# A batched attention and mixture-of-experts layer: stacks stored per head of a pair, division on GpSimd, the gate's softmax by four groups, the residual added by TensorE

## The chip, the cores and the metric

The kernel runs on one core of a Trainium2 chip. The metric is the device time of one execution in microseconds, lower is better. All times and busy shares are of that one core.

## The reference, cut to what matters

Batch 64, sequence 128, width 256, 16 heads of width 16, 8 experts of inner width 1024.

```python
def xattn(x, y, mask, Wq, bq, Wk, bk, Wv, bv, Wo, bo):      # y: context, 64 x 128 x 256
    q, k, v = x @ Wq.T + bq, y @ Wk.T + bk, y @ Wv.T + bv     # split into 16 heads of 16
    score = einsum('bqhd,bkhd->bhqk', q, k) / 4 + (1 - mask) * -1e9
    out = einsum('bhqk,bkhd->bqhd', softmax(score), v)
    return out.reshape(B, Sq, D) @ Wo.T + bo

def ffn(x, gate_w, w_gate, w_up, w_down):                    # expert-choice routing, 32 rows per expert
    affinity = softmax(x @ gate_w.T).transpose(0, 2, 1)
    gating, idx = top_k(affinity, 32)
    ...                                                      # silu(x_in @ w_gate) * (x_in @ w_up) @ w_down
    return zeros_like(x).at[bidx, idx].add(gating[..., None] * x_e)

x = x + tanh(g_xattn) * xattn(layernorm(x), ctx, mask, ...)
x = x + tanh(g_ffn) * ffn(layernorm(x), ...)
```

## The kernel before, in words

The program has two large stages: `attention` and then `moe`. The change lies in `attention`, which also computes the gate's softmax that `moe` ranks by.

`attention` works on 16 groups of four sequences (`G`, `GB`). A group has 16 units (`U`), a unit being four heads of one sequence. The order of the work is written out by hand: `slots` walks rounds r = -1 to 18 and in each round 16 slots s = 0 to 15, and every engine has a `step(r, s, n)` that says what it does in that slot. Slot n of the whole list is unit n. In a slot, TensorE multiplies scores for unit n+1, transposes the probabilities of unit n-2 and multiplies unit n-4 by v, and then does one job of the table `JOBS` (lines 230 to 232). VectorE masks the scores of unit n and takes the row minimum of the negated scores (line 573), and subtracts the float16 high part from the transposed probabilities (line 582). ScalarE takes the exponentials (line 501) and the high part (line 509). Each engine executes its own list strictly in order; semaphores tie the lists together.

A round r holds the projections k (slots 2, 3), q (4, 5) and v (8, 11) of group r, the transposes `xnT` of its normalised input (0, 1), and for group r-2 the transposes `oT` of the attention output `on` (6, 7), the output projection `wo` (9, 10), and the transposes `xlnT` of the second layer norm (14, 15). The gate's logits `lg` of group r-3 are in slot 12. ScalarE and VectorE read a job's PSUM bank one slot after it.

Float32 precision of q and k is kept by splitting each into a high and a low float32r part (`qx`, `kx`, index x = 0 and 1). The scores need them stacked on the partitions of `qs` and `kb` as three blocks of 16 rows (`STACK`: high, low, high for q, high, high, low for k). The stacking goes through scratch tensors in DRAM: SyncE stores `qx` and `kx` (line 311, four stores of 128 partitions per group) and reads them back with `spread_half` (lines 272 to 283), one read for each head parity e, block n and tensor, so 12 reads for each half of a group, each of which writes 16 partitions. `spread_half(g, 0)` is issued in slot 9 of round g, `spread_half(g, 1)` in slot 0 of round g+1. Everything SyncE issues goes through one queue in this order. Slot 0: `x_in`, `yT`, then `spread_half`. Slot 1: the mask. Slot 3: the residual `x_res`. Slots 4 and 5: the stores of k. Slots 6 and 7: those of q. Slot 9: `spread_half`. Slot 12: the store of `x2`. Slot 14: the store of `xln`, which waits for GpSimd's second normalisation.

VectorE's `outputs(p)` (lines 584 to 599), every second slot, takes two units: the reciprocal of the row sums, the sum of the three value parts, and the product `on` (line 598). In `read`, kind "wo", it computes `x2` = projection x tanh(g) + `x_res` (line 635) and starts the second layer norm. The gate's softmax for each group is two operations in slot 13 (lines 645, 646), an exponential on ScalarE (line 545) and four operations in slot 15 (lines 653 to 656). GpSimd's `step` (line 348): slot 2 turns the mask into `far` and waits for the mask's load; slot 5 adds the bias to `x_res`; slot 7 normalises the next input; slots 10 and 13 split v; slot 12 normalises `x2` into `xln`.

Of the kernel before, what the change touches and what calls it, by code (L numbers as in the profile page):

```python
# [30 lines left out]
P = 128  # L31
# [115 lines left out]
def attention(nc, c, a, x2_dram, xln_dram, q_dram, k_dram):  # L147
# [3 lines left out]
    with ExitStack() as ctx:  # L151
# [31 lines left out]
        rinv = r_.sb("rinv", [P, 2, 8], F32)  # L183
        osum = r_.sb("osum", [P, 2, 8, DH], F32)
# [5 lines left out]
        lg = r_.sb("lg", [P, GB, E], F32)  # L190
        lgx = r_.sb("lgx", [P, GB, E], F32)
        lmax = r_.sb("lmax", [P, GB], F32)
        lsum = r_.sb("lsum", [P, GB], F32)
# [20 lines left out]
        oT_full, oT_out, wo_full, x2_ready, xlnT_full, xlnT_out, lg_full, lgx_ready, lg_out, soft_link = (  # L214
            r_.sem(n) for n in ("oT_full", "oT_out", "wo_full", "x2_ready", "xlnT_full", "xlnT_out", "lg_full", "lgx_ready",
# [8 lines left out]
        heads_v = {"q": q_dram.rearrange("g x c (j e d) t -> g x e d (c j) t", e=2, d=DH),  # L224
                   "k": k_dram.rearrange("g x c (j e d) t -> g x e d (c j) t", e=2, d=DH)}
# [16 lines left out]
        def released(kind, g, i):  # L242

            sem = {"xnT": xnT_out, "k": k_split, "q": q_split, "oT": oT_out, "v": v32_ready, "wo": x2_ready, "lg": lgx_ready,
                   "xlnT": xlnT_out}[kind]
            return (sem, g + 1) if kind == "lg" else (sem, g * 2 + i + 1)
# [15 lines left out]
        def _(sp):  # L262
# [9 lines left out]
            def spread_half(g, half):  # L272
                sp.wait_ge(q_stored, 32 * (g + 1))
                sp.wait_ge(k_stored, 32 * (g + 1))
                if g:
                    sp.wait_ge(score_full, (g - 1) * U + (half + 1) * U // 2)
                t = slice(half * 2 * S, (half + 1) * 2 * S)
                for e in range(2):
                    for n in range(3):
                        rows = slice(e * 64 + n * DH, e * 64 + (n + 1) * DH)  # L280
                        sp.dma_start(raw(qs[half][rows]).rearrange("d c j t -> d (c j) t"), heads_v["q"][g % 2, STACK["q"][n], e][:, :, t]).then_inc(spread[half], 16)
                        sp.dma_start(raw(kb[half][rows, :, :, e, :]).rearrange("d c j t -> d (c j) t"), heads_v["k"][g % 2, STACK["k"][n], e][:, :, t]
                                     ).then_inc(spread[half], 16)

            def step(r, s, n):
# [14 lines left out]
                if s == 3 and 0 <= r - 2 < G:  # L300
                    if r > 2:
                        sp.wait_ge(x2_ready, (r - 2) * 2)
                    sp.dma_start(x_res[:], x_v[r - 2]).then_inc(xres_loaded, 16)
                for name, at, dram, tile, split, stored in (("k", 4, k_dram, kx, k_split, k_stored), ("q", 6, q_dram, qx, q_split, q_stored)):
                    if s in (at, at + 1) and 0 <= r < G:
                        i = s - at
                        if r >= 2:
                            for half in range(2):
                                sp.wait_ge(spread[half], 16 * 12 * (r - 1))
                        sp.wait_ge(split, r * 2 + i + 1)  # L310
                        sp.dma_start(dram[r % 2, :, i].rearrange("x p t -> p x t"), raw(tile[:, i])).then_inc(stored, 16)
# [15 lines left out]
        def _(pool):  # L327
# [19 lines left out]

            def step(r, s, n):
                if s == 2 and 0 <= r < G:
# [36 lines left out]
        def _(pe):  # L386
            pe.wait_ge(w_ready, 1)
# [4 lines left out]
            def scores(u):  # L392
                g, b, m = u // U, u % U // UB, u % UB
                half, ch, t = b // 2, m // 2, slice((b % 2) * S, (b % 2 + 1) * S)
                if u % (U // 2) == 0:
                    pe.wait_ge(spread[half], 16 * 12 * (g + 1))
# [40 lines left out]
            def rows(out, name, src, n, full):  # L437
                for b in range(2):
                    t = slice((2 * n + b) * S, (2 * n + b + 1) * S)
                    for ch in range(DC):  # L440
                        end = nc.tensor.matmul(out[:, b * D:(b + 1) * D], src[:, ch, t], w[name][:, ch, :], start=(ch == 0), stop=(ch == DC - 1))
                end.then_inc(full, 1)

            def job(kind, g, i):
# [45 lines left out]
        def _(act):  # L490
            act.wait_ge(w_loaded, 64)
            nc.scalar.activation(w["q"][:], w["q"][:], ACT.Copy, scale=-0.25).then_inc(w_ready, 1)
            act.wait_ge(const_loaded, 80)
# [17 lines left out]
            def read(kind, g, i):  # L511
# [6 lines left out]
                if kind == "k":  # L518
                    act.wait_ge(k_full, g * 2 + i + 1)
                    if g:  # L520
                        act.wait_ge(k_stored, 32 * g)
                    nc.scalar.activation(kx[:, i, 0, :], ps[:], ACT.Identity, bias=bqk[:, 1, i:i + 1]).then_inc(khi_ready, 1)
                if kind == "q":
                    act.wait_ge(q_full, g * 2 + i + 1)
                    if g:
                        act.wait_ge(q_stored, 32 * g)
# [6 lines left out]
                if kind == "v":  # L533
# [3 lines left out]
                    nc.scalar.activation(v32[:, i].rearrange("p b d -> p (b d)"), ps[:], ACT.Copy).then_inc(v32_ready, 1)  # L537
                if kind == "xlnT":
# [4 lines left out]
                if kind == "lg":  # L543
                    act.wait_ge(lgx_ready, g + 1)
                    nc.scalar.activation(lgx[:], lg[:], ACT.Exp).then_inc(lg_out, 1)

            def step(r, s, n):
# [4 lines left out]
                if 0 <= n < NU:  # L552
                    exps(n)

# [3 lines left out]
        def _(dve):  # L558
# [25 lines left out]
            def outputs(p):  # L584

                g, b, half = p // 8, p % 8 // 2, p % 2
# [5 lines left out]
                nc.vector.tensor_reduce(osum[:, half], o[:, :, 0:3 * DH].rearrange("p h (n d) -> p h d n", d=DH),  # L592
                                        AXX, ALU.add).then_inc(o_read, 1)
# [25 lines left out]
            def read(kind, g, i):  # L619
# [9 lines left out]
                if kind == "wo":  # L629
                    dve.wait_ge(wo_full, g * 2 + i + 1)  # L630
                    dve.wait_ge(xres_biased, (g + 1) * GB)
                    if g and i == 0:
                        dve.wait_ge(x2_stored, g * 16)
                        dve.wait_ge(xln_ready, g * GB)
                    nc.vector.scalar_tensor_tensor(
                        out=x2[:, 2 * i:2 * i + 2, :], in0=ps[:].rearrange("p (b d) -> p b d", b=2), scalar=c["tg"][:, 0:1],
                        in1=x_res[:, 2 * i:2 * i + 2, :], op0=ALU.mult, op1=ALU.add).then_inc(x2_ready, 1)
                    if i:
                        dve.wait_ge(x2_ready, (g + 1) * 2)
                        norm(x2, 1, norm_at[1, g], stats2_ready)  # L640
                if kind == "lg":
                    chain = Chain(dve, soft_link, g * 5)
                    dve.wait_ge(lg_full, g + 1)
                    l3 = ps[:, 0:GB * E].rearrange("p (b e) -> p b e", e=E)
                    chain.link(nc.vector.tensor_reduce(lmax[:], l3, AXX, ALU.max))
                    nc.vector.tensor_tensor(lg[:], l3, lmax[:].unsqueeze(2).to_broadcast([P, GB, E]),
                                            ALU.subtract).then_inc(lgx_ready, 1)

            def softmax_end(g):
                chain = Chain(dve, soft_link, g * 5)  # L650
# [673 lines left out]
```

## Time and profile before

| | before |
|---|---|
| time, median of three runs (range) | 2048.59 us (2046.27 to 2051.76) |
| the profiled execution's own time | 2047.52 us |
| its span | 2045.8 us |
| busy over the span: PE, VectorE, ScalarE, GpSimd | 88%, 75%, 52%, 28% |
| mean granted TensorE clock | 0.931 |

PE is TensorE's matmul stream, PEld its weight loads, DVE is VectorE, ACT is ScalarE, POOL is GpSimd, SP is SyncE, and SPq is SyncE's issuing of DMAs. The page's overview in 40 slices of 51 us shows two regimes. In the first 16 slices the DMA engines are busy nine tenths and more and VectorE eight to nine tenths; that is `attention`. From about 812 us on TensorE is busy nine tenths in every slice while DMA and ScalarE are at a half; that is `moe`. The chain that ended last runs almost wholly through `moe`; the page does not follow it back into `attention`, so the limit of that stage has to be read from windows and timelines of it.

### The profile page before, as it was taken

The page shows a single profiled execution, that of the slowest core. Times are in us where ns is not written, and L with a number is a line of the kernel's source. Part 1 is how long each engine was busy: PE and PEld are TensorE (multiplying, and loading weights), DVE is VectorE, ACT ScalarE, POOL GpSimd, SP SyncE. Part 2 cuts the span into 40 slices and gives each one's busy share as a digit, 9 for nine tenths or more (in the row PEclk, how much of TensorE's full clock was granted, in tenths as well). Part 3 has the DMA queues.
Part 4 walks back from the last instruction along what each step waited for, and adds up shares of the span by engine and source line. Part 5 has one row for each costly group of instructions (what it writes and reads, how often), then busy time and mean ns, then how long its engine had stood idle before and what let it go on. Part 6 is the DMA issues. An engine that isn't in the chain of part 4 may idle for free.

```text
span 2045.8 us, 36636 instructions
## 1 busy us (share of the span) xinstructions
PE 1808.4 (88%) x11912; PEld 1552.9 (76%) x11912; DVE 1536.8 (75%) x4747; ACT 1058.7 (52%) x2212; POOL 582.9 (28%) x647
## 2 busy tenths in 40 slices
PE   2588888988888885389999999999999999999994
PEld 1477676766676674378888888888888888888884
DVE  2699888898998885467776787776888766777654
ACT  1587777777777772434443445443444433444322
POOL 5344454555444533222120211211121110111000
PEclk9788989898889986689999999999999999999996
DMA  4999999999999972435353545535465443545315
GB/s 125 157 182 180 174 203 165 177 170 174 193 175 174 194 95 92 161 131 173 118 191 104 186 164 184 193 126 173 138 234 190 156 138 118 207 140 195 96 59 180
DMA packets 230124, 326.55 MB, mean 160 GB/s; under 512 B 17840, under 2 KB 182832, under 8 KB 227888
## 3 DMA queue, kind: packets, MB, share of 16 engines
q1 hardware_dynamic: 229936, 324.22, 64.7%
q8 instruction: 97, 1.59, 0.4%
q14 instruction: 91, 0.75, 0.2%
HBM read 231.88 MB, written 92.27 MB: 158 GB/s over the span
## 4 chain that ended last, share of the span: by engine, by line
PE 56%; DMA 1%; SPq 1%; POOL 1%; DVE 1%; ACT 0%; issue 0%; DVEq 0%; ACTq 0%
PE e_y L940 6%; PE e_y L939 6%; PE e_y L938 6%; PE e_g L921 6%; PE e_g L922 6%; PE e_g L923 6%; PE e_u L921 6%; PE e_u L923 6%; PE e_u L922 6%; PE e_beside L958 2%; PE e_beside L980 2%; POOL e_xlo L1113 1%; SPq L861 0%; PE e_beside L965 0%; DMA y<-e_cy 0%
## 5 line engine op out<-in xcount | busy, mean ns | idle before, releaser
L1086 ACT ACTIVATE e_hh<-e_g 128x512 f32<-128x512 f32 x256 | 153.1, 598 | 533.7 <-PE e_g L923 533.7
L501 ACT ACTIVATE a_prob<-a_negs,a_negmax 128x128 f32<-128x128 f32 x1024 | 326.2, 391 | 135.0 <-DVE a_negmax L573 133.2
L1263 DVE TENSOR_TENSOR e_hh<-e_u,e_hh 128x512 f32<-128x512 f32 x256 | 176.8, 691 | 288.3 <-PE e_u L923 287.5
L1107 POOL TENSOR_TENSOR e_xr<-e_xf,e_xr 128x256 fp32r<-128x256 f32 x128 | 108.8, 879 | 645.3 <-ACT e_xr L1009 645.3
L939 PE MATMUL e_y<-e_wlo,e_hhi 128*128 128x256 f32 x1024 | 289.7, 283 | 0.0
L940 PE MATMUL e_y<-e_whi,e_hlo 128*128 128x256 f32 x1024 | 289.5, 283 | 0.0
L938 PE MATMUL e_y<-e_whi,e_hhi 128*128 128x256 f32 x1024 | 288.5, 282 | 0.6 <-DVE e_hlo L1269 0.6
L1177 DVE TENSOR_TENSOR e_wlo<-e_stage,e_whi 128x1024 fp32r<-128x1024 f32 x192 | 242.9, 1266 | 3.6 <-ACT e_whi L1003 3.5
L401 PE MATMUL a_score<-a_kb,a_qs 128*128 128x256 f32 x512 | 163.7, 404 | 91.2 <-DVE a_negmax L573 64.5
L573 DVE CUSTOM_DVE_ANT_0 a_negs<-a_score,a_far 128x128 f32<-128x128 f32 x1024 | 234.1, 284 | 0.6 <-issue 0.5
L1003 ACT ACTIVATE e_whi<-e_stage 128x1024 fp32r<-128x1024 f32 x192 | 202.0, 1053 | 39.1 <-DMA e_stage<-wu 39.1
L921 PE MATMUL e_g<-e_xr,e_whi 128*128 128x512 f32 x512 | 204.9, 400 | 10.9 <-POOL e_xr L1107 10.9
L582 DVE TENSOR_TENSOR a_pT<-a_pT_ps,a_pT 128x512 f16<-128x512 f32 x256 | 175.9, 687 | 42.2 <-ACT a_pT L509 42.2
L938 PEld LDWEIGHTS e_y<-e_whi,e_hhi 128*128 128x128 f32 x1024 | 195.5, 191 | 10.8 <-DVE e_hlo L1269 0.8
L401 PEld LDWEIGHTS a_score<-a_kb,a_qs 128*128 128x128 f32 x512 | 96.1, 212 | 141.3 <-DVE a_negmax L573 66.8
L939 PEld LDWEIGHTS e_y<-e_wlo,e_hhi 128*128 128x128 f32 x1024 | 195.5, 191 | 9.9
L922 PE MATMUL e_g<-e_xr,e_whi 128*128 128x512 f32 x512 | 202.1, 395 | 0.0
L923 PE MATMUL e_g<-e_xr,e_wlo 128*128 128x512 f32 x512 | 200.2, 391 | 0.0
L921 PE MATMUL e_u<-e_xr,e_whi 128*128 128x512 f32 x512 | 199.8, 390 | 0.0
L923 PE MATMUL e_u<-e_xr,e_wlo 128*128 128x512 f32 x512 | 199.7, 390 | 0.0
L922 PE MATMUL e_u<-e_xr,e_whi 128*128 128x512 f32 x512 | 199.7, 390 | 0.0
L1269 DVE TENSOR_TENSOR e_hlo<-e_hh,e_hhi 128x512 fp32r<-128x512 f32 x256 | 189.3, 739 | 8.8
(140 smaller groups left out, 3829.0 us busy)
## 6 DMA issues: line engine op xcount, KB each, us to landing
e_stage<-wg SPq DMA_DIRECT2D x64, 512.0 KB, 6.2
e_stage<-wu SPq DMA_DIRECT2D x64, 512.0 KB, 5.2
e_stage<-wd SPq DMA_DIRECT2D x64, 512.0 KB, 5.4
a_qs<-q_scratch SPq DMA_DIRECT2D x192, 128.0 KB, 8.3
a_kb<-k_scratch SPq DMA_DIRECT2D x192, 128.0 KB, 8.9
k_scratch<-a_kx SPq DMA_DIRECT2D x32, 512.0 KB, 10.3
q_scratch<-a_qx SPq DMA_DIRECT2D x32, 512.0 KB, 6.8
rows_in<-e_gx SPq DMA_DIRECT2D x16, 1024.0 KB, 3.8
```

Source lines behind the costliest of these rows:

```text
L401: end = nc.tensor.matmul(score_ps[u % 2][:, 2 * i:2 * i + 2, :], qs[half][:, ch, j, t], kb[half][:, ch, j, :, t], start=True, stop=True)
L501: end = nc.scalar.activation(prob[:, u % 4, h, :], negs[:, u % 2, h, :], ACT.Exp, scale=-1.0, bias=negmax[:, u % 2, h:h + 1])
L573: end = nc.vector.tensor_tensor_reduce(out=negs[:, u % 2, h, :], in0=score_ps[u % 2][:, h, :], in1=far[:, g % 2, b, :], scale=1.0, scalar= ...
L921: nc.tensor.matmul(out, w1, xr[:, q % 2, 0, ch, :], start=(ch == 0), stop=False)
L922: nc.tensor.matmul(out, w1, xr[:, q % 2, 1, ch, :], start=False, stop=False)
L923: end = nc.tensor.matmul(out, w2, xr[:, q % 2, 0, ch, :], start=False, stop=(ch == DC - 1))
L938: nc.tensor.matmul(out, hhi[:, t % 2, of], w1, start=(j == 0 and n % 2 == 0), stop=False, skip_group_check=True)
L939: nc.tensor.matmul(out, hhi[:, t % 2, of], w2, start=False, stop=False, skip_group_check=True)
L940: end = nc.tensor.matmul(out, hlo[:, t % 2, of], w1, start=False, stop=(j == FC - 1), skip_group_check=True)
L1003: nc.scalar.activation(whi[:, w % RING, k, :], stage[:, z % STAGES, :], ACT.Copy).then_inc(w_hi, 1)
L1177: nc.vector.tensor_tensor(wlo[:, w % RING, k, :], stage[:, z % STAGES, :], whi[:, w % RING, k, :], ALU.subtract).then_inc(w_lo, 1)
L1269: nc.vector.tensor_tensor(hlo[:, t % 2, :], hh[:, t % 2, :], hhi[:, t % 2, :], ALU.subtract).then_inc(h_ready, 1)
```

## The change

1. Stacks. The scratch tensors get the layout group, chunk, parity e, block n, d, j, t. Each of the three blocks is now stored, high part twice: per tensor and half of the channels six stores of 64 partitions in the place of one of 128. The read-back takes all three blocks in one DMA of 48 partitions for each chunk, parity and tensor: 8 reads for each half in the place of 12. The columns of Wq and Wk are permuted on the host (`by_pair`) so that the heads of one parity lie on adjacent partitions.
2. Division. The product `on` moves from VectorE to GpSimd (`divide`), every second slot, at the head of the slot's work; `rinv` and `osum` become rings of four.
3. Gate's softmax. ScalarE copies the logits of each group to `lg`; the maximum, exponential, sum and division run once for four groups, in slots 14 and 15 of four rounds.
4. Residual. Wo is scaled by tanh(g) once; TensorE adds `x_res` in PSUM with one matmul against the identity per sequence (two for each `wo` job), and ScalarE copies the result to `x2`.

```diff
             def spread_half(g, half):
-                sp.wait_ge(q_stored, 32 * (g + 1))
-                sp.wait_ge(k_stored, 32 * (g + 1))
+                sp.wait_ge(q_stored, 192 * (g + 1))
+                sp.wait_ge(k_stored, 192 * (g + 1))
...
-                for e in range(2):
-                    for n in range(3):
-                        rows = slice(e * 64 + n * DH, e * 64 + (n + 1) * DH)
-                        sp.dma_start(raw(qs[half][rows]).rearrange("d c j t -> d (c j) t"), heads_v["q"][g % 2, STACK["q"][n], e][:, :, t]).then_inc(spread[half], 16)
...
+                for ch in range(DC):
+                    for e in range(2):
+                        rows = slice(e * 64, e * 64 + 3 * DH)
+                        sp.dma_start(raw(qs[half][rows, ch]), read_v["q"][g % 2, ch, e][:, :, t]).then_inc(spread[half], 16)
+                        sp.dma_start(raw(kb[half][rows, ch, :, e, :]), read_v["k"][g % 2, ch, e][:, :, t]).then_inc(spread[half], 16)
...
-                        sp.dma_start(dram[r % 2, :, i].rearrange("x p t -> p x t"), raw(tile[:, i])).then_inc(stored, 16)
+                        for n, x in enumerate(STACK[name]):
+                            for e in range(2):
+                                sp.dma_start(write_v[name][r % 2, i, n, e], raw(tile[e * 64:(e + 1) * 64, i, x])).then_inc(stored, 16)
...
+            def divide(p):
+                g, b, half = p // 8, p % 8 // 2, p % 2
+                pool.wait_ge(o_read, p + 1)
+                pool.wait_ge(rinv_ready, p + 1)
+                if p % 8 == 0 and g:
+                    pool.wait_ge(oT_full, g * 2)
+                nc.gpsimd.tensor_tensor(on[:, b, half * P:(half + 1) * P].rearrange("p (h d) -> p h d", d=DH), osum[:, p % 4],
+                                        rinv[:, p % 4, :].unsqueeze(2).to_broadcast([P, 8, DH]), ALU.mult).then_inc(on_ready, 1)
+
             def step(r, s, n):
+                if n % 2 == 0 and 0 <= n - LO < NU:
+                    divide((n - LO) // 2)
...
+                    if name == "o":
+                        end = nc.tensor.matmul(out[:, b * D:(b + 1) * D], c["id32"][:], x_res[:, 2 * n + b, :], start=False, stop=True)
...
                 if kind == "wo":
                     pe.wait_ge(oT_out, (g + 1) * 2)
+                    pe.wait_ge(xres_biased, (g + 1) * GB)
                     rows(out, "o", oT, i, wo_full)
...
+                if kind == "wo":
+                    act.wait_ge(wo_full, g * 2 + i + 1)
+                    if g and i == 0:
+                        act.wait_ge(x2_stored, g * 16)
+                        act.wait_ge(xln_ready, g * GB)
+                    nc.scalar.activation(x2[:, 2 * i:2 * i + 2, :].rearrange("p b d -> p (b d)"), ps[:], ACT.Copy).then_inc(x2_ready, 1)
...
                 dve.wait_ge(pv_done, 2 * p + 2)
-                if p >= 2:
-                    dve.wait_ge(on_ready, p - 1)
-                nc.vector.reciprocal(rinv[:, half, :], o[:, :, 3 * DH:VP].rearrange("p h n -> p (h n)")).then_inc(rinv_ready, 1)
...
+                if p >= 4:
+                    dve.wait_ge(on_ready, p - 3)
...
-                dve.wait_ge(rinv_ready, p + 1)
-                dve.wait_ge(o_read, p + 1)
-                if p % 8 == 0 and g:
-                    dve.wait_ge(oT_full, g * 2)
-                nc.vector.tensor_tensor(on[:, b, half * P:(half + 1) * P].rearrange("p (h d) -> p h d", d=DH), osum[:, half],
-                                        rinv[:, half, :].unsqueeze(2).to_broadcast([P, 8, DH]), ALU.mult).then_inc(on_ready, 1)
...
-                if s == 15 and 0 <= r - 3 < G:
-                    softmax_end(r - 3)
+                if s == 14 and r - 3 in (3, 7, 11, 15):
+                    softmax((r - 3) // 4)
+                if s == 15 and r - 3 in (3, 7, 11, 15):
+                    softmax_end((r - 3) // 4)
```

## Rows read from the trace of the kernel before

**Rows 1.** Windows of the two stages: length, busy per engine (count), clock, DMA, GB/s

```profile
65.00:800.00 735.00, 618.38 (x4911) 502.43 (x4909) 646.04 (x3371) 542.53 (x1471) 340.44 (x377) 0.89 0.97 168
800.00:2046.00 1246.00, 1171.23 (x6944) 1038.66 (x6944) 877.40 (x1327) 506.64 (x724) 208.84 (x227) 0.96 0.47 156
```

**Rows 2.** Windows of one steady round, cut where the DMA traffic changes; same columns

```profile
418.40:424.00 5.60, 3.81 (x40) 2.94 (x38) 5.03 (x27) 4.05 (x11) 2.96 (x3) 1.00 0.94 291
424.00:437.80 13.80, 13.03 (x96) 8.75 (x97) 13.17 (x66) 13.02 (x35) 0.00 (x0) 1.00 1.18 125
437.80:444.80 7.00, 3.92 (x38) 3.01 (x36) 6.57 (x39) 3.95 (x12) 3.79 (x7) 0.92 1.06 368
444.80:447.50 2.70, 2.70 (x16) 2.31 (x15) 2.27 (x14) 2.55 (x7) 2.60 (x3) 0.59 0.15 53
447.50:461.20 13.70, 13.16 (x117) 12.12 (x117) 12.24 (x64) 8.18 (x23) 10.77 (x12) 0.98 1.14 126
461.20:462.40 1.20, 1.11 (x12) 0.91 (x10) 0.77 (x8) 1.20 (x5) 1.20 (x2) 0.50 0.89 304
462.40:464.20 1.80, 0.81 (x5) 0.84 (x5) 1.19 (x3) 1.80 (x7) 1.72 (x3) 0.50 0.06 20
```

**Rows 3.** SyncE, the mask's load: duration (ns), first and last start (us)

```profile
L299 SPq DMA_DIRECT2D a_mask<-mask x14: 431/432/1428, 103.0 to 698.1; - x14
```

**Rows 4.** DMA issues, 100 to 700 us: count, KB each, median us to landing

```profile
a_qs<-q_scratch SPq DMA_DIRECT2D x158, 128.0 KB, 8.2
...
k_scratch<-a_kx SPq DMA_DIRECT2D x26, 512.0 KB, 10.4
```

**Rows 5.** Windows where only the read-back runs, and where only stores of q run

```profile
46.00:60.00 14.00, 0.00 (x0) 0.00 (x0) 0.00 (x0) 0.00 (x0) 8.55 (x10) 0.56 1.17 112
...
486.00:488.00 2.00, 0.58 (x8) 0.34 (x4) 1.61 (x8) 0.89 (x2) 1.41 (x2) 1.00 1.05 406
```

**Rows 6.** Timeline of SyncE's issues: start, duration

```profile
469.77 0.43 SPq L281 DMA_DIRECT2D a_qs<-q_scratch  x1
470.24 0.43 SPq L282 DMA_DIRECT2D a_kb<-k_scratch  x1
```

**Rows 7.** VectorE groups, 100 to 700 us: count, busy us, mean ns, idle before

```profile
L598 DVE TENSOR_TENSOR a_on<-a_osum,a_rinv 128x128 f32<-128x128 f32 x105 | 44.7, 426 | 16.3 <-PE a_m_ps L429 6.3 <-DVE a_osum L592 0.5
...
L635 DVE SCALAR_TENSOR_TENSOR a_x<-a_m_ps,keep_tg,a_x_res 128x512 f32<-128x512 f32 x26 | 19.3, 742 | 0.7 <-PE a_m_ps L441 0.3
...
L655 DVE TENSOR_TENSOR a_lgx<-a_lgx,a_lmax 128x32 f32<-128x32 f32 x12 | 2.3, 192 | 0.4
```

**Rows 8.** Timeline of VectorE: start, duration

```profile
406.40 0.85 DVE L598 TENSOR_TENSOR a_on<-a_osum,a_rinv 128x128 f32<-128x128 f32 x1
...
413.46 0.29 DVE L598 TENSOR_TENSOR a_on<-a_osum,a_rinv 128x128 f32<-128x128 f32 x1
413.67 0.15 DVE L571 COPY a_after<-a_score 128x1 f32<-128x1 f32 x1
```

**Rows 9.** Timeline of GpSimd

```profile
412.92 4.85 POOL L345 TENSOR_SCALAR a_xln<-a_x,a_mv,a_rstd 128x256 f32<-128x256 f32 x4
...
440.10 0.62 POOL L353 TENSOR_SCALAR a_far<-a_mask 128x512 f32<-128x512 f32 x1 [18.55 <-DMA a_mask<-mask]
```

**Rows 10.** Timeline of TensorE; in brackets idle before and its releaser

```profile
417.92 0.63 PE L429 MATMUL a_m_ps<-keep_id,a_xln 128*128 128x128 f32 x4 [1.68 <-POOL a_xln L345]
...
437.97 0.63 PE L429 MATMUL a_m_ps<-keep_id,a_on 128*128 128x128 f32 x4
...
448.86 1.97 PE L441 MATMUL a_m_ps<-a_wo,a_oT 128*128 128x256 f32 x8
```

**Rows 11.** GpSimd's and ScalarE's groups nearest to the new operations, 100 to 700 us

```profile
L357 POOL TENSOR_TENSOR a_x_res<-a_x_res,a_bo 128x256 f32<-128x256 f32 x52 | 36.7, 735 | 12.0 <-DMA a_x_res<-x 12.0
...
L537 ACT ACTIVATE a_v<-a_m_ps 128x512 f32<-128x512 f32 x26 | 15.6, 598 | 22.3 <-PE a_m_ps L441 22.2
```

More of the change, by code:

```diff
@@ L189, in attention @@
         xlnT = r_.sb("xlnT", [P, DC, T], F32)
[L190 to L193, printed above, removed]
+        lg = r_.sb("lg", [P, 16, E], F32)
+        lgx = r_.sb("lgx", [P, 16, E], F32)
+        lmax = r_.sb("lmax", [P, 16], F32)
+        lsum = r_.sb("lsum", [P, 16], F32)
         score_ps = [r_.ps(f"score{i}", [P, HU, S], F32) for i in range(2)]
@@ L223, in attention @@
         xln_v = xln_dram.rearrange("(g b) p d -> g p b d", b=GB)
[L224 to L225 removed]
+        write_v = {n: dram.rearrange("g c e n d j t -> g c n e (d j) t") for n, dram in (("q", q_dram), ("k", k_dram))}
+        read_v = {n: dram.rearrange("g c e n d j t -> g c e (n d) j t") for n, dram in (("q", q_dram), ("k", k_dram))}
         STACK = {"q": (0, 1, 0), "k": (0, 0, 1)}
@@ L395, in scores @@
                 if u % (U // 2) == 0:
-                    pe.wait_ge(spread[half], 16 * 12 * (g + 1))
+                    pe.wait_ge(spread[half], 16 * 8 * (g + 1))
                 if u >= 2:
@@ L440, in rows @@
                     for ch in range(DC):
-                        end = nc.tensor.matmul(out[:, b * D:(b + 1) * D], src[:, ch, t], w[name][:, ch, :], start=(ch == 0), stop=(ch == DC - 1))
+                        end = nc.tensor.matmul(out[:, b * D:(b + 1) * D], src[:, ch, t], w[name][:, ch, :], start=(ch == 0),
+                                               stop=(ch == DC - 1 and name != "o"))
+                    if name == "o":
+                        end = nc.tensor.matmul(out[:, b * D:(b + 1) * D], c["id32"][:], x_res[:, 2 * n + b, :], start=False, stop=True)
                 end.then_inc(full, 1)
@@ L543, in read @@
                 if kind == "lg":
-                    act.wait_ge(lgx_ready, g + 1)
-                    nc.scalar.activation(lgx[:], lg[:], ACT.Exp).then_inc(lg_out, 1)
+                    act.wait_ge(lg_full, g + 1)
+                    if g % 4 == 0 and g:
+                        act.wait_ge(lgx_ready, g // 4)
+                    nc.scalar.activation(lg[:, g % 4 * GB:(g % 4 + 1) * GB, :].rearrange("p b e -> p (b e)"), ps[:, 0:GB * E],
+                                         ACT.Copy).then_inc(lg_read, 1)
             def step(r, s, n):
@@ L628, in read @@
                                                    op0=ALU.add, op1=ALU.subtract).then_inc(q_split, 1)
[L629 to L650, printed above, removed]
+                if kind == "wo" and i:
+                    dve.wait_ge(x2_ready, (g + 1) * 2)
+                    norm(x2, 1, norm_at[1, g], stats2_ready)
@@ L651, in softmax_end, with softmax @@
+            def softmax(q):
+                chain = Chain(dve, soft_link, q * 4)
+                dve.wait_ge(lg_read, q * 4 + 4)
+                chain.link(nc.vector.tensor_reduce(lmax[:], lg[:], AXX, ALU.max))
+                nc.vector.tensor_tensor(lgx[:], lg[:], lmax[:].unsqueeze(2).to_broadcast([P, 16, E]),
+                                        ALU.subtract).then_inc(lgx_ready, 1)
+            def softmax_end(q):
+                chain = Chain(dve, soft_link, q * 4)
                 chain.n = 1
-                dve.wait_ge(lg_out, g + 1)
+                dve.wait_ge(lg_out, q + 1)
@@ L671, in step @@
                     norm(x_in, 0, norm_at[0, r + 1], stats_ready)
-                if s == 15 and 0 <= r - 3 < G:
-                    softmax_end(r - 3)
+                if s == 14 and r - 3 in (3, 7, 11, 15):
+                    softmax((r - 3) // 4)
+                if s == 15 and r - 3 in (3, 7, 11, 15):
+                    softmax_end((r - 3) // 4)
             slots(step)
```

44 lines of the change are left out of this document (23 added, 21 removed).

## The prediction

> **What bounds the kernel now.** I read the windows of the two stages first. Up to 800 us VectorE is busy 646 of 735 us, TensorE 618, and the DMA share is 0.97; after 800 us TensorE is busy 94% at a DMA share of 0.47 [rows 1]. The change touches only the first stage. The second one has the same instructions after it and starts when the first ends, so every microsecond is won or lost in the rounds. The mask is loaded once a round: 13 rounds took 698.1 - 103.0 = 595.1 us, 45.8 us each [rows 3].
>
> Next, one steady round in windows cut where the traffic changes [rows 2]. Its queue of transfers goes like this: 5.6 us for the store of `xln`, `x_in` and `yT` at 291 GB/s; 13.8 us of read-back at 125 GB/s with the DMA engines full (1.18); 7.0 us for mask, `x_res` and the stores of k and q at 368 GB/s; 2.7 us almost idle, since the second read-back waits until q has landed; 13.7 us of read-back at 126 GB/s; 1.2 us for the store of `x2`; 1.8 us idle, until GpSimd delivers `xln`. The sum is 45.8, the round. So the transfers are one chain through the round, with 1.8 us of true slack. The engines are a second one: in the two read-back windows TensorE is busy 13.03 of 13.8 and 13.16 of 13.7 us, in the other 18.3 us VectorE is busy 15.8. Neither chain alone is the bound. What shortens only one gains little.
>
> **Part 1, stacks: reading.** Bytes stay: 12 reads of 128 KB [rows 4] are 1.57 MB per half before, 8 of 192 KB after. What changes is the width. A read of 16 partitions runs at 112 GB/s where nothing else moves [rows 5]; 1 and 2 KB rows to all 128 partitions ran at 291 in the first window [rows 2]. 48 partitions are not in the trace; the bounds are 112 and 291. Linear in the partitions: 112 + (32/112) x 179 = 163 GB/s, so 1.57 MB take 9.6 us in place of 13.8 and 13.7. I take this value since it is nearer to the 16-partition row, as 48 is. Ends: 5.4 and 14.0 us per half.
>
> **Storing.** Before, k and q of a group are 4 stores of 512 KB [rows 4], 2.10 MB. After, 24 stores of 128 KB, 3.15 MB, each from 64 partitions. Stores from 128 partitions run at 406 GB/s [rows 5], the 16-partition read at 112. Linear at 64 partitions: 112 + (48/112) x 294 = 238 GB/s, 13.2 us. Issuing does not bind: one every 0.47 us [rows 6] is 11.3 us for 24. That is the lower end; the upper is 28 us at 112 GB/s. Mask and `x_res` (0.79 MB) keep 368 GB/s, 2.1 us. So the third window grows from 7.0 to 15.3 us: the reading gives 8.3 us and the storing takes 8.3 us.
>
> These rates fit a rule. The Trainium skill (SBUF — State Buffer, "Door 1: The DMA port swizzle") says that a transfer's rate is that of the SBUF ports its partitions reach: 16 partitions reach 4 of 16 ports (about 109 GB/s), 64 reach 8 (about 218, measured 196), 128 all. The 112 and 406 GB/s here agree; no row has 64. By its 218 GB/s the stores would take 14.4 us; it speaks against this half of the change, and is the second rival's rule.
>
> The DMA chain after: 5.6 + 9.6 + 15.3 + 2.7 + 9.6 + 1.2 = 44.0 us, with the slack of 1.8 us used up.
>
> **Part 2, division.** VectorE loses line 598: 44.7 us busy and 16.3 us idle before it over 105 [rows 7], 0.58 us each, 8 a round, at most 4.6 us. The quick ones cost it 0.21 us from start to start, but some last 0.85 us [rows 8], at times when GpSimd is working. GpSimd gets 8 products of 128x128. A 128x256 one lasts 735 ns there [rows 11]; the bounds are half of it and all of it, I take 0.5 us, 4 us a round for an engine busy 23 of 45.8 us [rows 2]. The load is hidden; the order is not. `divide` stands first in its slot, and GpSimd then waits for VectorE's sums, with everything else behind it:
> - In slot 12 the normalisation of `x2` stands behind it. Its four passes now begin at 412.92 [rows 9], after some 1.4 us of its own small steps, so at 411.5. The sums of this slot are ready at about 413.4, where line 598 starts [rows 8]. With 0.5 us of product: 413.9, that is 2.4 us later. TensorE already waits 1.68 us for this result [rows 10]; SyncE's store of `xln` with `x_in`, `yT` and the read-back waits too. VectorE has work of its own for part of it; bounds 0 and 2.4, I take 1.1 us on the engines' chain, halfway.
> - In slot 2 GpSimd waits 18.55 us for the mask, which lands at 440.10 [rows 9]. The product of slot 4 stands behind that, and TensorE's transposes of `on` need it at 437.97 [rows 10]. With the mask as late as now: 440.1 + 0.6 + 0.5 = 441.2, a wait of 3.2 us a round. The shorter read-back ahead of the mask brings it 4.2 us forward, so I count nothing; that cover hangs on part 1.
> - The ring of four gives VectorE eight slots before it needs a product back, so it waits for none.
>
> **Part 3, softmax.** Six operations of about 0.19 us [rows 7] a group, 1.1 us, become a quarter: 0.8 us less on VectorE, and an exponential on ScalarE, which waits for it, becomes a copy. Four wider passes remain in four rounds, nothing to measure.
>
> **Part 4, residual.** VectorE loses 2 x 0.742 = 1.5 us [rows 7]. TensorE gets 4 matmuls; 8 of this shape last 1.97 us [rows 10], so 0.25 each, 1.0 us (0.8 if pipelined), in slots 9 and 10 where it is full: 0.8 on the path. ScalarE gets two copies of 0.6 us [rows 11]; it is busy 34.8 of 45.8 us [rows 2], and its copies take the place of VectorE's pass ahead of the norm: nothing. `x_res` has its bias three slots before TensorE's new wait.
>
> **The engines' chain after.** VectorE loses 4.6 + 0.8 + 1.5 = 6.9 us, but in the two read-back windows TensorE is full and it buys nothing. In the remaining 18.3 us lie half of the products (2.3 us) and the softmax (0.8): -3.1. TensorE +0.8, late `xln` +1.1: -1.2. The granted clock is 0.59 at 444.8 to 447.5 and 0.50 at 461.2 to 464.2 [rows 2], each after TensorE sat idle; the first of these idle times is a wait for VectorE, who is relieved just there. At full clock 2.7 + 3.0 us of such work would be 2.8 us shorter; I take half, 1.6. So 45.8 - 1.2 - 1.6 = 43.0 us, with ends of 42 and 44.6.
>
> **Sum.** The longer chain sets the round: 44.0, a gain of 1.8 us. 16 rounds: -28.8. The first read-back runs with all engines idle [rows 5] and shortens by 4.4 us; the stores ahead of it, the last half of q alone being exposed (0.79 MB at 238 against 0.52 MB at 406), lengthen by 2.0; a little is lost in the last round's longer way through ScalarE: together -2. The profiled execution took 2047.5 us (span 2045.8): 2047.5 - 28.8 - 2 = 2016.7. The median of the three runs is 2048.6, 1.1 us above. I say 2017.
>
> **Rivals.**
> 1. *The stores overlap better, and the engines become the bound.* Stores of alternating parities leave from different partitions; if they run side by side, 24 stores take their issue time of 11.3 us and the DMA chain is 42.1. The engines set 43.0: 2047.5 - 2.8 x 16 - 2 = 2001, down to 1985 with 42. For it: the first window's mixed traffic is near 300 GB/s. Against it: the 16-partition reads also change their partitions from one to the next and still stay at 112. Chance 0.22.
> 2. *Half the partitions, half the rate.* Stores at 406/2 = 203 GB/s take 15.5 us, and the DMA chain is 46.3: 2047.5 + 0.5 x 16 - 2 = 2053, slower. It decides from about 210 GB/s downward, where the chain passes 45.8 us. For it: the read from 16 partitions shows how strongly the width rules. By the page's 218 the chain is 45.2 and the time 2036, by its 196 it is 46.9 and 2063. Chance 0.18, over 2036 to 2063.
> 3. *GpSimd's order.* The mask comes as late as now, or VectorE's slot is late: the 3.2 us of the `on` transposes and the full 2.4 us of `xln` make the engines' chain 43.0 + 3.2 + 1.3 = 47.5: 2047.5 + 1.7 x 16 - 2 = 2073. It decides if less than 3.2 us of the read-back's gain reaches the mask. Chance 0.10.
> 4. *The layout does nothing for the reading* (the slow side is DRAM). Then the DMA chain is 52.3 us and the time about 2150. Only the 16-partition rows speak for this, and they can't tell the sides apart. Chance 0.04.
>
> **The numbers.** The forecast has 0.46, over 2000 to 2042. Of it 0.03 is within 0.3% (2042 to 2054.7, about what a measurement of this kernel can tell from no change); of rival 2, 0.03 is faster, 0.08 the same, 0.07 slower. Faster: 0.43 + 0.22 + 0.03 = 0.68; same 0.11; slower 0.07 + 0.10 + 0.04 = 0.21. The range takes in rival 1 and rival 2: 1984 to 2064.
>
> **What would show it.** The mask's interval should be near 44.0 us. Windows with read-back alone should show 150 to 190 GB/s; 112 is rival 4. The stores' windows should show about 238; 203 is rival 2, near 280 is rival 1. Line 598's work should appear on GpSimd at 0.5 us each. TensorE's wait for `xln` should grow from 1.68 to at most 4.1 us, and the transposes of `on` should wait for nothing; a wait for GpSimd there of 3 us is rival 3. VectorE should be busy some 6 us less a round. The prediction is wrong if the stage keeps its length although both rates are as forecast: then a chain that I don't see carries the round.

## The result and the profile after

The changed kernel takes 2035.4 us (median of 5 runs, 2032.7 to 2036.4), the kernel before 2048.6. The ratio is 0.9933, with a 95% interval of 0.9919 to 0.9947: faster by 0.7%, a small change but clear of the noise. Forecast were 2017 us, 1.5%. So the direction is right, the time lies in the range, and the gain is less than half of the forecast one: 13 us in place of 32.

| | before | after |
|---|---|---|
| span of the profiled execution | 2045.8 us | 2031.0 us |
| start of the mask's load in round 2, the third of 16 | 103.0 us | 105.9 us |
| the next 13 rounds, each | 45.8 us | 44.5 us |
| from the last load, in round 15, to the first instruction of `moe` on VectorE | 113.6 us | 112.9 us |
| `moe` | 1234.1 us | 1234.3 us |

The round, from the mask's load (SyncE; duration in ns, first and last start), against [rows 3], and VectorE's first instruction of `moe`, at 811.73 us before:

```profile
L299 SPq DMA_DIRECT2D a_mask<-mask x14: 594/594/1146, 105.9 to 683.8; - x14
```

```profile
796.70 0.17 DVE L1263 MEMSET e_ones<- 128x128 f32 x1 [0.61 <-PEq L151]
```

(683.8 - 105.9) / 13 = 44.45 us. The span is 14.8 us shorter: the 13 steady rounds give -17.2 us, the rest after the last load (round 15 and the rounds 16 to 18, in which the groups run out) gives -0.7, the start takes 2.9 and `moe` 0.2. Forecast were -23.4 for the 13 rounds, -5.4 for the other three of the sum's 16 rounds, and -2 for the start.

One steady round of the changed kernel in windows, cut where the traffic changes, against [rows 2] (length, busy per engine with counts, granted clock, DMA share, GB/s):

```profile
413.00:418.00 5.00, 5.00 (x39) 4.88 (x39) 3.34 (x22) 4.53 (x13) 3.14 (x5) 0.53 0.98 299
418.00:428.30 10.30, 10.30 (x87) 7.37 (x86) 9.35 (x48) 9.83 (x27) 0.40 (x1) 1.00 1.16 171
428.30:435.00 6.70, 5.28 (x43) 3.63 (x42) 6.67 (x37) 5.15 (x15) 4.33 (x8) 1.00 1.08 371
435.00:437.60 2.60, 2.60 (x22) 2.38 (x23) 2.28 (x15) 2.60 (x8) 2.45 (x3) 1.00 0.83 232
437.60:441.40 3.80, 3.80 (x30) 3.48 (x30) 3.18 (x19) 2.96 (x9) 3.80 (x4) 1.00 0.81 174
441.40:443.00 1.60, 1.60 (x17) 1.49 (x16) 1.11 (x10) 1.60 (x6) 1.23 (x4) 1.00 0.01 3
443.00:456.00 13.00, 8.99 (x88) 8.42 (x87) 9.71 (x54) 8.58 (x24) 9.12 (x11) 0.97 0.88 165
456.00:457.40 1.40, 1.22 (x6) 1.25 (x7) 0.00 (x0) 0.10 (x1) 1.31 (x3) 0.50 0.31 105
```

The first read-back takes 10.3 us at 171 GB/s, where it took 13.8 at 125. The stores run at 371 GB/s as long as they are backed up (third line), then fall to 232 and 174 with the DMA engines no longer full. In the second read-back's window TensorE is busy only 8.99 of 13.0 us and VectorE 9.71: here both wait. The transfers are faster, and the engines stand still in a place where they did not before. The timeline says for whom. TensorE:

```profile
407.29 0.36 PE L436 MATMUL a_o_ps<-a_v,a_pT 128*128 128x49 bf16 x8
411.85 1.09 PE L442 MATMUL a_m_ps<-keep_id,a_xln 128*128 128x128 f32 x4 [4.20 <-POOL a_xln L347]
...
431.37 0.63 PE L442 MATMUL a_m_ps<-keep_id,a_on 128*128 128x128 f32 x4 [0.51 <-POOL a_on L356]
```

The wait for `xln` was 1.68 us [rows 10] and is 4.20. After it the same four transposes last 1.09 us, not 0.63: the granted clock is 0.53 in the first window above. And GpSimd, which delivers `xln`:

```profile
405.08 0.40 POOL L356 TENSOR_TENSOR a_on<-a_osum,a_rinv 128x128 f32<-128x128 f32 x1 [3.54 <-DVE a_osum L621]
405.44 0.20 POOL L342 TENSOR_TENSOR a_rstd<-a_mv,a_eps 128x4 f32<-128x4 f32 x1
405.73 1.03 POOL L344 TENSOR_TENSOR a_rstd<-a_rstd,a_minus_half 128x4 f32<-128x4 f32 x1
406.86 4.85 POOL L347 TENSOR_SCALAR a_xln<-a_x,a_mv,a_rstd 128x256 f32<-128x256 f32 x4
...
430.12 0.62 POOL L366 TENSOR_SCALAR a_far<-a_mask 128x512 f32<-128x512 f32 x1 [8.20 <-DMA a_mask<-mask]
430.82 0.40 POOL L356 TENSOR_TENSOR a_on<-a_osum,a_rinv 128x128 f32<-128x128 f32 x1
```

In slot 12 GpSimd sits idle for 3.54 us until VectorE has the sums, does a product of 0.40 us that nobody needs soon, and then begins the normalisation that everybody waits for. VectorE's statistics for it were ready at 402.93:

```profile
402.56 0.37 DVE L631 BATCH_NORM_AGGREGATE a_mv<-a_stats 128x2 f32<-128x6 f32 x4
...
404.45 0.50 DVE L621 TENSOR_REDUCE a_osum<-a_o_ps 128x128 f32<-128x384 f32 x1
...
413.41 0.16 DVE L601 COPY a_after<-a_score 128x1 f32<-128x1 f32 x1 [2.99 <-PE a_score L414]
```

So 405.44 in place of about 403.0, 2.4 us late, and VectorE then stands idle for 2.99 us itself. Over 600 us of rounds the waits are as follows (us in total, times, longest):

```profile
POOL a_on L356 <- DVE a_osum L621: 128.6, 49, 8.6
...
PE a_m_ps L442 <- POOL a_xln L347: 54.8, 13, 4.4
...
DVE a_stats L627 <- ACT a_x L561: 15.8, 13, 1.2
...
PE a_m_ps L442 <- POOL a_on L356: 6.1, 7, 1.6
```

TensorE's wait for `xln` is 4.2 us in every round. The wait for the products of `on`, the third rival, is 0.5 us a round.

The start is the second place. SyncE's issues of the first round, before:

```profile
35.75 2.08 SPq L311 DMA_DIRECT2D k_scratch<-a_kx  x2
39.30 2.78 SPq L311 DMA_DIRECT2D q_scratch<-a_qx  x2
44.55 0.33 SPq L281 DMA_DIRECT2D a_qs<-q_scratch  x1
```

and after:

```profile
36.01 6.37 SPq L313 DMA_DIRECT2D k_scratch<-a_kx  x10
42.42 7.65 SPq L313 DMA_DIRECT2D q_scratch<-a_qx  x12
51.92 0.62 SPq L282 DMA_DIRECT2D a_qs<-q_scratch  x1
```

Twelve stores of 128 KB take 7.65 us to issue, 0.64 us each, where the prediction took 0.47 from the reads of 16 partitions [rows 6]. So the first read-back begins 7.4 us later, and with all engines idle nothing hides it. By the load of the mask in round 2, 4.5 of the 7.4 us have been made up.

### The profile page after: what moved, and what is told of

Read it like the earlier page. It is cut to its first block, busy times and chain, and to the rows that moved or that the text cites. A ratio compares the mean times of both kernels' runs of the same rounds, so it can differ in the third digit from the quotient of the medians.

```text
span 2031.0 us, 36955 instructions
## 1 busy us (share of the span) xinstructions
PE 1794.1 (88%) x12040; PEld 1560.5 (77%) x12040; DVE 1456.7 (72%) x4511; ACT 1073.7 (53%) x2249; POOL 633.7 (31%) x775
## 4 chain that ended last, share of the span: by engine, by line
PE 57%; DMA 1%; POOL 1%; SPq 1%; ACT 0%; issue 0%; DVE 0%; DVEq 0%; ACTq 0%
PE e_y L956 6%; PE e_y L955 6%; PE e_y L954 6%; PE e_g L937 6%; PE e_g L938 6%; PE e_g L939 6%; PE e_u L937 6%; PE e_u L939 6%; PE e_u L938 6%; PE e_beside L974 2%; PE e_beside L996 2%; POOL e_xlo L1129 1%; SPq L877 0%; DMA y<-e_cy 0%; PE e_beside L981 0%
## 5 line engine op out<-in xcount | busy, mean ns | idle before, releaser
L414 PE MATMUL a_score<-a_kb,a_qs 128*128 128x256 f32 x512 | 159.5, 396 | 43.2 <-DMA a_kb<-k_scratch 29.3
L956 PEld LDWEIGHTS e_y<-e_whi,e_hlo 128*128 128x128 f32 x1024 | 195.5, 191 | 0.0
```

The lines of the kernel that those rows point to most:

```text
L956: end = nc.tensor.matmul(out, hlo[:, t % 2, of], w1, start=False, stop=(j == FC - 1), skip_group_check=True)
```

## The experiments

Each kernel was timed against the kernel before, which took 2046.2 to 2049.6 us (medians) in the different sessions; so a difference of some 3 us between two experiments may be noise. "The mended kernel" is the first of them. The diffs leave out lines that only follow from the ones shown.

**1. GpSimd's order.** Theory A: the late `xln` holds the round. Theory B, the prediction's: the chain of transfers does.

```diff
-                if n % 2 == 0 and 0 <= n - LO < NU:
+                due = n % 2 == 0 and 0 <= n - LO < NU
+                if due and s != 12:
                     divide((n - LO) // 2)
...
                     normalise(x2, xln, 1, r - 2, stats2_ready, rstd2_link, xln_ready)
+                if due and s == 12:
+                    divide((n - LO) // 2)
```

> The changed kernel with one move: in slot 12 GpSimd normalises x2 first and does the product after it. Theory A (GpSimd's order holds the round): the normalisation starts 2.1 us earlier, TensorE's wait for xln falls from 4.2 us a round to about 2, and the granted clock no longer falls to half there; 1.5 to 2.5 us a round, so about 2003 us (1995 to 2012). Theory B (the chain of transfers holds the round): nothing, 2035 within 5.

2002.2 us, ratio 0.9775 (0.9747 to 0.9803): one product of 0.4 us, moved behind its neighbour, is worth 33 us. The round is 42.8 us ((661.6 - 105.7) / 13):

```profile
L299 SPq DMA_DIRECT2D a_mask<-mask x14: 593/595/677, 105.7 to 661.6; - x14
```

```profile
400.23 0.95 PE L445 MATMUL a_m_ps<-keep_id,a_xln 128*128 128x128 f32 x4 [1.83 <-POOL a_xln L347]
```

The wait for `xln` is back at 1.83 us. The traffic of a round is the same in both kernels, so the chain of transfers can be no longer than 42.8 us, and it was not what held the changed kernel at 44.5. Theory B falls. The clock was only in part what I said: after this wait too the transposes last 0.95 us, so at this place it still falls (0.60 and 0.55 in the windows of 2 us from 400 and 402, 1.00 from 404). But it is back sooner, and over 100 to 700 us the granted clock is 0.95 against 0.92.

The order also explains the end of the stage. From the last load of the mask to `moe` it is 767.1 - 661.6 = 105.5 us, where the changed kernel has 112.9:

```profile
767.09 0.17 DVE L1266 MEMSET e_ones<- 128x128 f32 x1 [0.60 <-PEq L151]
```

**2. The stacks alone,** the kernel before with part 1.

> The kernel before with part 1 alone (the new layout, 24 stores, 16 reads of 48 partitions). Theory A: the transfers get shorter, but the engines' chain was as long; only TensorE's wait for kb of about 1.1 us a round goes: 2030 to 2038 us. Theory B (transfers hold the round): the whole shortening of the transfer chain, 2 us a round or more, 2015 or less. By the prediction's own sum for this part alone: 2017 to 2020.

2040.0 us, ratio 0.9965 (0.9951 to 0.9978): -8 us, a little less than theory A's range says, and far from the prediction's sum for this part. The round is (691.0 - 106.0) / 13 = 45.0 us where it was 45.8:

```profile
L298 SPq DMA_DIRECT2D a_mask<-mask x14: 594/594/600, 106.0 to 691.0; - x14
```

Experiment 1 shows that these transfers fit into rounds of 42.8 us. If they alone had held the round, it would have lost 3.0 us, 48 in all; it lost 0.8. So the engines' chain of the kernel before was 45.0 us long. The trace agrees: in 600 us TensorE waits once for `kb`, 3.6 us, and 61 times for VectorE's row minimum, 49.4 us.

**3. All but the stacks,** the changed kernel with the old layout.

> The changed kernel with the old stacks: parts 2 to 4 alone. Both theories: the mask lands as late as before, the product of slot 4 stands behind it and TensorE waits about 3 us a round for the transposes of on; xln is late too and delays the next read-back. Slower than before, about 2080 us (2060 to 2100). If it is at or under 2048, the product behind the mask costs nothing and the third rival's reasoning falls.

2084.4 us, ratio 1.0166 (1.0131 to 1.0200). Parts 2 to 4 alone are slower than the kernel before. The reason is in the trace (waits over 600 us):

```profile
PE a_m_ps L441 <- POOL a_on L355: 54.3, 12, 6.8
PE a_m_ps L441 <- POOL a_xln L346: 50.4, 12, 4.4
```

TensorE waits 4.5 us a round for `on` (0.5 with the new stacks) and 4.2 us for `xln`. This is the third rival of the prediction in full: with the mask late, the product that stands behind it comes too late, and the shorter read-back is the cover that hides it. The rival's wait was 3.2 us and its time 2073.

**4. The product back on VectorE,** the changed kernel without part 2.

```diff
                                         AXX, ALU.add).then_inc(o_read, 1)
+                dve.wait_ge(rinv_ready, p + 1)
+                dve.wait_ge(o_read, p + 1)
+                if p % 8 == 0 and g:
+                    dve.wait_ge(oT_full, g * 2)
+                nc.vector.tensor_tensor(on[:, b, half * P:(half + 1) * P].rearrange("p (h d) -> p h d", d=DH), osum[:, p % 4],
+                                        rinv[:, p % 4, :].unsqueeze(2).to_broadcast([P, 8, DH]), ALU.mult).then_inc(on_ready, 1)
```

> The changed kernel with the product back on VectorE: parts 1, 3 and 4. Theory A: VectorE has 4 us more work a round, but xln is not late: near the changed kernel or below, 2020 to 2035 us. If VectorE's load is what matters: 2045 or more.

2037.8 us, ratio 0.9954 (0.9936 to 0.9972), 3 us over theory A's range, and its interval overlaps that of the changed kernel (0.9919 to 0.9947). So part 2 as it stands gives next to nothing: VectorE's relief and GpSimd's order cancel. With the order mended it gives 36 us (2037.8 to 2002.2).

**5. Half as many stores.** In the mended kernel one store takes both halves of the channels, issued in slots 5 (k) and 7 (q).

```diff
-                        for n, x in enumerate(STACK[name]):
-                            for e in range(2):
-                                sp.dma_start(write_v[name][r % 2, i, n, e], raw(tile[e * 64:(e + 1) * 64, i, x])).then_inc(stored, 16)
+                        for n, x in enumerate(STACK[name]):
+                            for e in range(2):
+                                sp.dma_start(write_v[name][r % 2, :, n, e].rearrange("c p t -> p c t"),
+                                             raw(tile[e * 64:(e + 1) * 64, :, x])).then_inc(stored, 16)
```

> The kernel with GpSimd's order mended (norm_first, 2002 us), with the stores of both channel halves in one: 12 stores of 256 KB a group in the place of 24 of 128 KB. Theory: a store of 128 KB drains in about 0.35 us (395 GB/s seen) and costs 0.64 us to issue, so issuing is what holds the stores (205 GB/s). Then the first read-back begins about 4 us earlier than in norm_first and a round gains 0 to 1 us: 1985 to 1998. Rival: the ports of 64 partitions hold the stores at some 205 GB/s; then 2002 within 4, and no window of stores above 220 GB/s.

1984.7 us, ratio 0.9686 (0.9655 to 0.9717), at the lower edge of the theory's range. The first read-back begins at 51.32 us, 1.7 us earlier than in the mended kernel, not 4: the stores of k now wait for the second half of the channels. The round is 41.7 us against 42.8, a little more than the 1 us expected at most. That the mended kernel gains by shorter transfers also says what holds it: the transfers more than the engines. In its 600 us of rounds TensorE waits 16.1 us for `kb`, with merged stores 5.4. The start supports issuing as the cause. From 42 to 50 us, in the first round, the 128 KB stores run at 203 GB/s in the mended kernel, about 128 KB each 0.64 us, and the merged ones at 269, from the same 64 partitions.

```profile
L299 SPq DMA_DIRECT2D a_mask<-mask x14: 588/594/1091, 101.8 to 644.0; - x14
```

**6. The same in the changed kernel,** with GpSimd's order as it was.

> The changed kernel (2035 us) with the merged stores alone, GpSimd's order as it was. Theory: its steady round is held by the late xln, not by the stores, so only the start gains: the first read-back some 2 to 4 us earlier, 2027 to 2034. Rival (the transfers hold its round as well): it gains like norm_first did, 15 us or more, 2020 or less.

2031.3 us, ratio 0.9910 (0.9886 to 0.9934). The round stays:

```profile
L299 SPq DMA_DIRECT2D a_mask<-mask x14: 591/594/882, 101.4 to 681.4; - x14
```

(681.4 - 101.4) / 13 = 44.6 us against 44.5; only the start is 4.5 us earlier. The same edit gives 17 us with the order mended and 4 us without, as the theory said. That is the second way to see that the late `xln` was the bound.

**7. Stores by half.** In the mended kernel, the loops over n and e are exchanged, so that three stores in a row leave from the same 64 partitions.

```diff
-                        for n, x in enumerate(STACK[name]):
-                            for e in range(2):
+                        for e in range(2):
+                            for n, x in enumerate(STACK[name]):
```

> norm_first with the stores of one parity all before those of the other, so that neighbours in the queue leave from the same 64 partitions. If alternation is what let the stores run at 395 GB/s when they were backed up, they now stay near 205 to 220 GB/s there: the stores' windows get 3 to 4 us longer a round and the time 2015 to 2040. If 64 partitions alone can give 395, no change: 2002 within 4.

1997.6 us, ratio 0.9757 (0.9717 to 0.9797), no change outside the noise against the mended kernel's 2002.2. A window where the stores are backed up and nothing else moves (GpSimd's wait for `x_res` ended at 415.17, the next read-back is issued from 423.59):

```profile
416.00:418.00 2.00, 2.00 (x19) 1.93 (x18) 1.50 (x11) 1.80 (x6) 2.00 (x4) 0.62 1.09 404
```

404 GB/s, and 387 in the mended kernel from 422 to 424 us, where `x_res` has landed too. The 205 to 220 that come with alternation as the cause are not seen. Alternation from one store to the next is not what makes them fast. No run has longer stretches from one half of the partitions than three stores, 384 KB.

**8. Reads that alternate,** in the mended kernel, between the halves of the partitions: q even, q odd, k even, k odd, where before q and k of one parity followed each other.

```diff
                     for e in range(2):
                         rows = slice(e * 64, e * 64 + 3 * DH)
                         sp.dma_start(raw(qs[half][rows, ch]), read_v["q"][g % 2, ch, e][:, :, t]).then_inc(spread[half], 16)
+                    for e in range(2):
+                        rows = slice(e * 64, e * 64 + 3 * DH)
                         sp.dma_start(raw(kb[half][rows, ch, :, e, :]), read_v["k"][g % 2, ch, e][:, :, t]).then_inc(spread[half], 16)
```

> norm_first with the reads of the read-back ordered so that neighbours alternate between the two halves of the partitions (q even, q odd, k even, k odd). If ports hold the reads at 160 GB/s, alternating lets two run side by side: windows of reads alone above 200 GB/s, a round up to 2 us shorter where TensorE waited for kb: 1985 to 2000. If it is not ports: 160 GB/s and 2002 within 4.

1984.3 us, ratio 0.9678 (0.9644 to 0.9713): 18 us less for an exchanged order. The time is as expected, the rate is not. A window of the second read-back, here and in the mended kernel:

```profile
428.00:432.00 4.00, 4.00 (x48) 3.95 (x47) 4.00 (x28) 3.44 (x11) 3.56 (x4) 1.00 1.16 190
```

```profile
434.00:438.00 4.00, 4.00 (x43) 3.77 (x41) 3.40 (x21) 3.42 (x10) 2.34 (x3) 1.00 1.16 165
```

190 against 165 GB/s. Two reads do not run side by side, which would be over 200; in the first round, with all engines idle, the order makes no difference at all (174 and 173 GB/s). Why it helps only later is open.

**9. The mask after the product.** In the mended kernel, GpSimd handles the mask in slot 4 in place of slot 2.

> norm_first with the mask handled in slot 4 after the product, so that no product stands behind the mask's wait. TensorE waited 11.9 us in 7 cases in 600 us for on there, 0.8 us a round: gain of up to 0.8 x 16 = 13 us, 1989 to 2000. If that wait is only shifted to the next one, 2002 within 3.

1998.8 us, ratio 0.9752 (0.9721 to 0.9783): 3 us, which the intervals do not separate from nothing.

**10. Without part 4,** the mended kernel with the residual on VectorE again.

> norm_first without part 4: VectorE scales and adds the residual again, TensorE has no identity matmuls, ScalarE no copies. Theory: part 4 moved work of 1.5 us a round off VectorE, put 0.85 us on TensorE in slots where it is full, and makes x2 later by the wait for ScalarE (1.2 us a round seen); since xln is the late item, part 4 costs 0 to 1 us a round: 1985 to 2002. If VectorE's load matters, it is slower: 2010 to 2025.

1996.8 us, ratio 0.9752 (0.9719 to 0.9784), 5 us less than with it, with intervals that overlap. So no gain of part 4 is shown: 2 x 0.74 us leave VectorE, but its statistics now wait 1.2 us a round for ScalarE's copy, ahead of the late `xln`.

**11. Merged stores, alternating reads and late mask together,** and **12. the same without part 4.**

> norm_first (2002 us), merged stores (1985), alternating reads (1984) and the late mask (1999) in one kernel. Theory: the first three shorten different stretches of the round (order on GpSimd, issue of the stores, the reads), so most of it adds until the engines' chain alone is left: 1965 to 1980. Rival: stores and reads gave the same slack twice: 1982 to 1986.

> best (1976.5 us) without part 4 (the residual back on VectorE). In norm_first taking part 4 away gave -5 us (2002.2 to 1996.8), near the noise. Theory: part 4 is worth nothing or costs up to 5 us: 1970 to 1978. Rival: with the transfers shorter the engines are the bound and VectorE's 1.5 us a round count: 1980 to 1995.

1976.5 us, ratio 0.9645 (0.9618 to 0.9672), and 1969.5 us, ratio 0.9618 (0.9600 to 0.9637). The first is in the theory's range, the second half a microsecond below it. The gains of 17, 18 and 3 us do not add up: together they give 26. Taking part 4 away gives another 7 us; all five of its times lie below all four of the kernel with it, though the intervals of the ratios still overlap. VectorE's 1.5 us a round did not count. The last kernel is 66 us faster than the changed one and is the fastest here. Its rounds take (625.1 - 100.8) / 13 = 40.3 us:

```profile
L301 SPq DMA_DIRECT2D a_mask<-mask x14: 589/594/595, 100.8 to 625.1; - x14
```

## Why the prediction was half right

**What bounds the kernel.** Two chains of nearly the same length. For the engines it is shown: with the transfers shortened, their chain is 45.0 us (experiment 2). That the transfers alone would have held the kernel before at about 45.8, or at 44.0 without their slack, is only argued from [rows 2]: no run has the mended order with the old stacks.

**Reading.** Forecast 163 GB/s and 9.6 us a half, from a line between two widths. Measured: 165 to 171 GB/s, 10.3 us for the first half. The size is right; no run shows that the rate lies on such a line.

**Storing.** The term was right for the wrong reason. Forecast were 13.2 us for 24 stores draining at 238 GB/s, with issuing too short to matter. Measured is 13.1 us for the whole of mask, `x_res` and stores (428.3 to 441.4), where I had 15.3. The stores drain at 387 to 404 GB/s and cost 0.64 us each to issue; all 24 take from 423.78 to 440.11 us, part of it under the read-back. The second rival (half the partitions, half the rate) needed less than 210 GB/s; its condition never held while stores were backed up. The chain of transfers, forecast at 44.0 us, is at most 42.8. The Trainium skill's rule of ports (SBUF — State Buffer, "Door 1: The DMA port swizzle") gave 218 GB/s, and the measurement decides against it for these stores. The section gives no direction for its measured rows. For the reads its table of ports agrees with the trace: 48 partitions reach 8 ports, but four of them serve 8 of the 48 and four serve 4, so an estimate from the page's 27.2 GB/s a port is 48/8 x 27.2 = 163 GB/s, and measured are 165 to 171. That my line gave 163 too is luck.

**The start.** Forecast -2, measured +2.9 us. The smaller of two steps that failed is the issue time of 0.47 us: it was taken from a DMA of another width. In the changed kernel's steady rounds it is hidden (experiment 6); in the first round it is on the path. Merged stores bring it 4.5 us forward.

**GpSimd's order.** This is the main step that failed. The prediction saw the wait, and its size: 2.4 us forecast for the normalisation, 2.4 measured; "at most 4.1" for TensorE's wait, 4.2 measured. But it put only 1.1 us of it on the engines' chain, called halfway between 0 and 2.4 (that is 1.2), on the ground that VectorE had work of its own for part of it. It then took the engines' chain as 43.0 us, under the 44.0 of the transfers, and so dropped it from the sum. In fact it was 44.5 us and the round. With the whole 2.4 us the prediction's own chain is 44.3. So the term was mis-sized by half, and with it the wrong chain was taken for the longer one. VectorE lost its cover: it waited 2.99 us in that slot, and 40.0 us in 600 us for TensorE's scores, against 9.8 before and 19.4 in the mended kernel. That it ran dry because the same change had taken its work away is read from the timelines and not tested by itself.

Two agreements of numbers here are luck. The forecast round of 44.0 us is near the measured 44.5, but it was the transfers' chain, which is at most 42.8. And the first rival's 2001 us (the engines' 43.0 us become the bound) is near the mended kernel's 2002; but there the transfers are the bound, since shortening them gives 17 and 18 us more (experiments 5 and 8). The engines' chain is at most 41.7 us once the order is mended (experiment 5).

**The clock.** I counted 1.6 us for the clock's return, called half of 2.8; from the rows it is 1.1 + 1.5 = 2.6 us, and half is 1.3. It returned where I said, and was lost elsewhere. Both windows before, 0.59 and 0.50 [rows 2], answer to 1.00 at 435 to 443 us and 0.53 at 413 to 418. Over the stage the clock went from 0.89 to 0.91.

**The other rivals.** The third (mask late, product behind it) did not decide, since the read-back shortened by 3.5 us, just over the 3.2 that it needs; experiment 3 takes the cover away and shows it. The fourth (the layout does nothing for the reads) is refuted by 171 against 125 GB/s.

**Softmax and residual.** VectorE's busy time in the 735 us of the stage fell from 646 [rows 1] to 572 us, 4.6 us a round in a window that now holds more of the work; forecast were some 6. That ScalarE's copies cost nothing was wrong: 1.2 us a round, on the way to `xln`. The ends of the engines' chain, 42 and 44.6, were also too near: with the prediction's own bounds for the two halved terms they are 40.9 and 45.9.

**The sum.** Forecast -31, measured -15 us in the span: so 16 us are missing: 5 us at the start, 6 in the 13 steady rounds (1.3 us each in place of 1.8) and 5 after the last load, where almost nothing was gained. The first is the issue time of the stores, by experiment 6. The other two go back to GpSimd's order: mended, the same stretches gain 22 and 7 us more (experiment 1).

## What to carry to other kernels

When work moves to an idle engine that executes in order, its place in that engine's list counts more than its length: ask what stands behind it and when its inputs come, and put work that nobody needs soon behind work that somebody waits for. A wait that lands on a chain may be written off against another engine's work only if that work is still there after the change. With two chains of nearly equal length, work out both after the change and do not halve an unknown on one of them: the half decides which of them is the round.

## What the runs showed of the hardware

- Stores of 128 KB from 64 partitions drain at 387 to 404 GB/s when they are backed up, alternating between the halves or three in a row from one, about as fast as those from 128 partitions (406) [rows 5]. Loads depend strongly on the width: 112 GB/s to 16 partitions, 159 to 174 to 48.
- Issuing costs differ by form. On SyncE a 16-partition read costs 0.47 us from start to start, a 48-partition read about 0.65, a 64-partition store 0.64. With 24 stores a round this is more than their transfer. The time is not fixed by a DMA's own form: the mask's load, the same in all kernels, takes 0.43 us before [rows 3] and 0.59 with the new stacks, where it stands behind reads of 48 partitions; in round 0, behind `yT`, it takes 0.47 in both. It looks as if each issue waited for the DMA before it; no run tests that.
- The order of loads changes their rate in steady rounds (165 against 190 GB/s in windows of 4 us), and not when the core is otherwise idle (173 and 174). Why is open.
